# Moving the first self-attention unit's projection and rope into the cross-attention tail, and splitting late weights in the last unit

## The chip, the cores and the metric

The kernel runs as one program on the 8 cores of one Trainium2 chip; each core computes 16 of the 128 batch rows. The metric is the time in device microseconds of the slowest core. Engines are named as in the profile: PE (TensorE), DVE (VectorE), ACT (ScalarE), POOL (GpSimd), SP (the queue that issues all DMAs here).

## The reference, cut to what matters

```python
x = x + cross_attention(layernorm(x), ctx_2048)   # 16 query heads of 128, 4 key/value heads, 257 keys
x = x + self_attention(layernorm(x))              # 32 query heads of 64, 8 key/value heads, rope, causal, 32 tokens
x = x + ffn(layernorm(x))                         # 704 wide, silu gate, top 2 of 8 low-rank experts

# inside self_attention
q, k, v = x @ Wq.T + bq, x @ Wk.T + bk, x @ Wv.T + bv
q, k = apply_rope(q), apply_rope(k)               # [x1*cos - x2*sin, x2*cos + x1*sin]
scores = (q @ k.T) * SCALE * key_weights          # one weight for each head
out = softmax(where(causal, scores, -inf)) @ v
y = out @ Wo.T + bo
```

x is (128, 32, 256) in float32, the context (128, 257, 256).

## The kernel before

A core holds its 16 rows of 32 tokens as 4 tiles of 128 tokens by 256 (`sb_x`). Every float32 operand of a large product is split into a float16 high and a float16 low part, and a product is three matmuls (high x high, low x high, high x low). Three blocks run one after the other, with a barrier between them: `cross_attention`, `self_attention`, `feed_forward`. In a block each engine has its program written out by hand; engines meet only at semaphores. `BankCount` works out, from a written order of PSUM uses, which of the ring's banks each use gets and how many fills and reads come before it.

**Weights.** `WeightStream` loads each weight piece in float32 (SP, `load`, L126), makes the high part on ACT (`high`, L135) and the low part on DVE (`low`, L141: the staged piece times a scale minus the high part, so two inputs from SBUF). Three staging buffers turn over: a load waits until an earlier piece's low part is done. The first 16 pieces are split during cross-attention, among them the self-attention's `Wqkv`. The other 17 (four of the self-attention's `Wo`, the router's `Wr`, `A`, four of gate and up, `Bg`, `Bu`, three of `Wd`, two of `Ad`) are shared out over the self-attention's stages -1 to 7, about two to a stage; `Bd` follows in the feed-forward.

**Cross-attention** goes over rows j = 0 to 15 in a pipeline: step j projects row j's keys and values, scores row j-1 and sums row j-2. The steps behind row 15 are the tail. In step 16 (`t == tiles`, `i == 0`) row 15 is scored; DVE makes 1/sum (`p_scl`, L677), and POOL multiplies the probabilities by it (`p_f`, L393). In step 17 (`i == 1`) PE turns row 15's probabilities (L772), ACT and DVE split them (`late`, L435, L561), PE sums values (L840, L844), ACT and DVE split the sum (L517, L750); DVE then makes `rot_q` (L758), the rope's cosine and sine times the head weights, two operations of 128x2048. In step 18 (`i == 2`) PE applies `Wo` for the last tile (48 matmuls, L780) and DVE adds it to x (L697). That ends the block.

**Self-attention** goes over 8 units, a unit being half of the heads of a tile (16 query and 4 key/value heads, 1536 columns of `Wqkv` in three chunks M0, M1, M2). Stage t projects and ropes unit t+1, scores unit t and sums unit t-1. Projection and rope of a unit: 18 matmuls 128x512 (L1316); DVE adds the biases (L1166); POOL multiplies the swapped queries with the sine (`a_qks`, L1045, two operations) and the queries with the cosine (`a_qkc`, L1058); DVE does the same for the keys (L1206, L1208) and adds the two products (L1244); ACT makes the high parts (L1134, L1139), DVE and POOL the low parts (L1290, L1073); PE turns them (L1309), ACT and DVE copy them out (L1086, L1111, L1216), and PE scores (L1391, L1396). Values go through DRAM (`v_rows`). In ACT's program of a stage the pieces' high parts stand behind the split of the sum (L1120) and ahead of the exponential (L1128); in DVE's the low parts of the stage before stand between the bias of M1 and that of M2. At the block's start SP loads the rope table, the last 1024 columns of the biases, the output bias, and the first two pieces.

**Feed-forward** begins with the layer norm of all four tiles and waits for every weight piece but `Bd`.

The lines of ACT and DVE that stand between the stages' own work:

```python
for n in pieces.get(t, ()):
    stream.high(act, n)           # ACT, ahead of the exponential of unit t
...
for n in pieces.get(t - 1, ()):
    stream.low(dve, n)            # DVE, between the biases of M1 and M2
```

## Time and profile before

| | |
|---|---|
| median of 3 runs | 545.06 us (543.82 to 546.7) |
| profiled execution | 544.75 us |
| its span, slowest core (5) | 542.2 us; the cores lie between 535.8 and 542.2 |
| cross-attention | 0 to 299.1 us |
| self-attention | 299.1 to 467.4 us |
| feed-forward | 467.4 to 542.2 us |

The span runs from the first to the last instruction of the slowest core; 2.55 us of the execution's time lie around it. All stretches below are of core 5. Views name an instruction by its line in the kernel, its engine and output<-inputs; "x2" behind a row means that two instructions stand in it, with the time from the first one's start to the last one's end.

### The profile page before, as it was taken

Reading aid. Unit: us, or ns where it says so; the run is one execution under the profiler, and the core shown is the slowest. Engines: PE = TensorE matmul, PEld = TensorE weight load, DVE = VectorE, ACT = ScalarE, POOL = GpSimd, SP = SyncE. Lnnn points to the kernel's source line nnn. Section 1 sums busy time; section 2 is a strip of 40 time slices with the busy share of each in tenths; the row PEclk is TensorE's granted clock in tenths of the full one; section 3 lists DMA queues with packets and bytes.
Section 4 is the critical chain, followed back from the end, with each engine's and each line's share of the span. In section 5 each row is a group of like instructions: output and inputs, shape, how many; then the busy total and the mean of one; then the engine's idle time right before and its main releaser. Section 6 shows DMA issues by size and latency. Waiting matters only on the chain. (4 is left out here: it accounts for less than half of the span.)

```text
span 542.2 us, 8645 instructions; the slowest of 8 cores (535.8 to 542.2 us)
## 1 busy us (share of the span) xinstructions
PE 411.0 (76%) x3070; PEld 250.6 (46%) x3070; DVE 375.6 (69%) x730; ACT 289.3 (53%) x754; POOL 245.6 (45%) x242
## 2 busy tenths in 40 slices
PE   2665889889887998989967546767776575489994
PEld 0223446546655575656646123444444354344542
DVE  4767788977588857877554487977989954375232
ACT  3454477766576576775540144556645655135540
POOL 1191467542583445634230475658645731305540
PEclk9897999999999999999986965988978967689997
DMA  8814112210110030000000431123202210000001
GB/s 243 235 17 122 59 60 61 60 61 20 41 60 22 7 113 19 5 2 10 0 1 0 132 108 32 37 64 83 84 20 60 59 33 0 12 1 0 1 0 39
DMA packets 18970, 26.87 MB, mean 50 GB/s; under 512 B 2800, under 2 KB 13520, under 8 KB 18656
## 3 DMA queue, kind: packets, MB, share of 16 engines
q1 hardware_dynamic: 18928, 26.33, 16.8%
q8 instruction: 24, 0.39, 0.3%
q14 instruction: 18, 0.15, 0.1%
HBM read 24.52 MB, written 1.80 MB: 49 GB/s over the span
## 5 line engine op out<-in xcount | busy, mean ns | idle before, releaser
L780 PE MATMUL proj<-wkv_hl,c_hl 128*128 128x512 f16 x384 | 93.3, 385 | 10.9 <-DVE k_b L566 5.0
L424 ACT ACTIVATE k_sq<-k_b 128x128 f16<-128x128 f32 x128 | 37.9, 298 | 52.3 <-DVE k_b L566 52.3
L780 PEld LDWEIGHTS proj<-wkv_hl,c_hl 128*128 128x128 f16 x384 | 36.1, 99 | 51.0 <-issue 10.4
L393 POOL TENSOR_TENSOR p_f<-p_f,p_scl 128x1028 f32<-128x1028 f32 x16 | 38.6, 2413 | 44.7 <-DVE p_scl L677 44.7
L1316 PE MATMUL a_proj<-a_wqkv,nT 128*128 128x512 f16 x144 | 40.6, 433 | 12.8 <-DVE nT L1269 6.9
L1536 POOL TENSOR_TENSOR m_h<-m_hf,m_h 128x512 f16<-128x512 f32 (+1 forms) x18 | 21.2, 1192 | 34.4 <-ACT m_h L1565 34.3
L494 ACT ACTIVATE p_f<-s_n,s_min 128x257 f32<-128x257 f32 x64 | 31.9, 501 | 7.2 <-DVE s_min L654 7.2
L780 PE MATMUL proj<-wq_hl,nT 128*128 128x512 f16 x96 | 25.7, 423 | 9.9 <-DVE wq_hl L141 5.3
L819 PE MATMUL score<-kT,qT 128*128 128x257 f16 x192 | 27.7, 281 | 6.4 <-DVE s_min L654 5.0
L1063 POOL TENSOR_TENSOR a_s<-a_s,a_pscl 128x512 f32<-128x512 f32 x8 | 9.1, 1141 | 51.7 <-DVE a_pscl L1260 51.7
L362 POOL TENSOR_SCALAR k_ms<-k_ss 128x8 f32<-128x8 f32 x16 | 3.1, 197 | 63.6 <-ACT k_sq L424 63.5
L561 DVE TENSOR_TENSOR late<-turn,late 128x512 f16<-128x512 f32 x32 | 20.7, 687 | 15.5 <-ACT late L435 15.5
L561 DVE TENSOR_TENSOR kT<-turn,kT 128x512 f16<-128x512 f32 x32 | 20.7, 688 | 15.5 <-ACT kT L435 15.5
L1664 DVE TENSOR_TENSOR m_hf<-m_up,m_sg 128x512 f32<-128x512 f32 (+1 forms) x18 | 12.1, 688 | 26.1 <-PE m_up L1744 10.9
L1316 PEld LDWEIGHTS a_proj<-a_wqkv,nT 128*128 128x128 f16 x144 | 14.7, 109 | 32.9 <-issue 8.3
L1045 POOL TENSOR_TENSOR a_qks<-a_qk,a_rot_q 128x512 f32<-128x512 f32 x16 | 27.2, 1720 | 5.5 <-DVE a_qk L1166 5.5
L1337 PE MATMUL a_proj<-a_wo,a_oT 128*128 128x256 f16 x192 | 28.9, 321 | 0.7 <-DVE a_oT L1223 0.7
L772 PE MATMUL turn<-ident,p_f 128*128 128x128 f32 (+1 forms) x136 | 20.6, 288 | 8.2 <-DVE kT L561 5.2
L364 POOL TENSOR_TENSOR k_r<-k_ms,minus_half 128x8 f32<-128x8 f32 x16 | 26.2, 1638 | 1.3
L373 POOL TENSOR_TENSOR c_hl<-c_in,c_hl 128x512 f16<-128x512 f32 x16 | 19.7, 1232 | 15.4 <-ACT c_hl L444 14.9
L840 PE MATMUL sum<-late,v_hl 128*128 128x128 f16 x384 | 25.4, 225 | 1.6 <-DVE late L561 1.6
L654 DVE CUSTOM_DVE_ANT_0 s_n<-score,mask_all 128x257 f32<-128x257 f32 x64 | 24.4, 420 | 1.2 <-PE score L819 1.2
(237 smaller groups left out, 1076.5 us busy)
## 6 DMA issues: line engine op xcount, KB each, us to landing
c_in<-in_ctx SPq DMA_DIRECT2D x16, 256.0 KB, 2.7
w_stage<-in_a_Wqkv SPq DMA_DIRECT2D x6, 512.0 KB, 4.3
w_stage<-in_Wo SPq DMA_DIRECT2D x4, 512.0 KB, 5.3
w_stage<-in_a_Wo SPq DMA_DIRECT2D x4, 512.0 KB, 6.9
a_v<-v_rows SPq DMA_DIRECT2D x32, 64.0 KB, 2.2
w_stage<-in_Wq SPq DMA_DIRECT2D x3, 512.0 KB, 8.0
biases<-in_bq SPq DMA_DIRECT2D x1, 1024.0 KB, 13.1
biases<-in_a_b SPq DMA_DIRECT2D x1, 1024.0 KB, 6.0
```

The source lines that it names most:

```text
L364: pool.tensor_tensor(k_r[:], k_ms[:], w["minus_half"][:, 0:KT * XKV], ALU.pow).then_inc(k_rs, 1)
L393: pool.tensor_tensor(p_f[:], p_f[:], p_scl[:].unsqueeze(2).broadcast_to([P, XKV, SE]), ALU.mult).then_inc(p_nd, 1)
L424: act.activation(k_sq[:, c, k * XD:(k + 1) * XD], k_b[:, c, k * XD:(k + 1) * XD], ACT.Square, accum_out=k_ss[:, c * XKV + k:c * XKV + k + ...
L494: ins = act.activation(p_fs[(j - 1) % 2][:, k, :], s_n[:, k, :], ACT.Exp, bias=s_min[:, k:k + 1], scale=-1.0, accum_out=p_sum[:, k:k + 1])
L561: dve.tensor_tensor(out, src(bank_t[turns.bank(t, i, name)][:]), high, ALU.subtract).then_inc(t_read, 1)
L654: dve.tensor_tensor_reduce(out=s_n[:, k, :], in0=bank_s[k % 2][:], in1=w["mask"][:], scale=-(XD ** -0.5), scalar=3e38, op0=ALU.add, op1=AL ...
L780: ins = pe.matmul(out[0:a.shape[-1], 0:b.shape[-1]], a, b, start=(n == 0), stop=(n == len(terms) - 1))
L819: ins = pe.matmul(bank_s[k % 2][:], qT[:, x, k, b].rearrange("p g s -> p (g s)"), kT[(i - 1) % 2][:, y, k, :], start=(n == 0), stop=(n == 2))
L840: pe.matmul(bank_o[:, k, :], v_hl[b][:, x, c, k * XD:(k + 1) * XD], pT[:, y, k, c, :], start=(k == 0 and c == 0 and n == 0), stop=False)
L1045: pool.tensor_tensor(qk_s[u % 2][:, 0:UH, a, :], qk[u % 2][:, 0:UH, 1 - a, :], w["rot_q"][:, 1, heads, a * ROT:(a + 1) * ROT], ALU.mult).t ...
L1316: ins = pe.matmul(out[:, 0:b.shape[-1]], a, b, start=(n == 0), stop=(n == len(terms) - 1))
L1337: ins = pe.matmul(bank_m[projs.bank(t, 0, "W")][:, 0:HID], oT[u % 2][:, a, n, g].rearrange("p b s -> p (b s)"), w["Wo"][:, b, (half(u) * U ...
```

## The change

1. **Unit 0's projection and rope in the cross tail.** In step 17 PE computes chunks A0 and A1 of unit 0's 1536 columns ahead of the turns of row 15, and A2 ahead of the turn of its last key and the sums. DVE adds the biases of A0 and A1 at the start of step 17, that of A2 and the keys' three rope products after the copy of the last key's probabilities, ahead of row 15's low part of the sum (L750). POOL does the three query products after A1's bias. DVE adds the products in step 18 ahead of the add to x. The self-attention's code for a unit's projection and rope now starts with unit 1 (`fresh(u)`); for unit 0 only the high and low parts are left at the block's start.
2. **`rot_q`** moves from DVE's end of step 17 to step 16, behind `p_scl` and ahead of row 14's low part (L750). Its table is loaded one step earlier.
3. **A buffer** `bridge` (128x4096 float32) is shared: `q_sq`, `k_b` and `k_n` in cross-attention, unit 0's `a_qk`, `a_qkc`, `a_qks` from the tail on (and those of every even unit), the output bias, and `sg`, `ds`, `df` in the feed-forward.
4. **Weight pieces.** The last 7 (`Bg`, `Bu`, three of `Wd`, two of `Ad`) are loaded into `Wqkv`'s space once unit 7's projection is done (stage 6), each into a place of its own. ACT makes three high parts in stage 7 ahead of the exponential, one behind the two copies of the probabilities, and three in stage 8; DVE makes all 7 low parts in stage 8, three ahead of unit 7's split of the sum and four behind it. The other 10 go to stages -1, -1, 0, 0, 1, 2, 3, 4, 5, 5. Stage -1's high parts on ACT move behind the unit's own work. `Bd` is staged in `Wqkv`'s space too.

```diff
@@ cross_attention
-        k_b = sb("k_b", [P, KT, XKV * XD])
+        k_b, k_n = (w["bridge"][:, 2048 + n * 1024:3072 + n * 1024]... for n in range(2))
-        q_sq = sb("q_sq", [P, XH * XD])
+        q_sq = w["bridge"][:, 0:XH * XD]
+        a_qk, a_qkc, a_qks = (... for ap in bridged(w["bridge"]))
+            out += ["A0", "A1", "A2"] if i == 1 and t == tiles else []
-                    if t == tiles and i == 0:
+                    if t == tiles - 1 and i == 3:
                         sp.wait_ge(c_lo, rows)
                         sp.dma_start(rot, ...); sp.dma_start(kw, ...)
@@ POOL, step 17
+                        pool.wait_ge(m_read, projs.emptied(t, 1, "A1"))
+                        pool.wait_ge(rot_qd, 1)
+                        for a in range(2):
+                            pool.tensor_tensor(a_qks[:, 0:UH, a, :], ...).then_inc(a_cd, 1)
+                        pool.tensor_tensor(a_qkc[:, 0:UH]..., ALU.mult).then_inc(a_cd, 1)
@@ DVE, start of step 17
+                        dve.wait_ge(w["a_bias_in"], 16)
+                        for c in range(2):
+                            bias_a(t, i, c, a_qk[:, 8 * c:8 * c + 8]..., slice(0, 512)).then_inc(m_read, 1)
@@ DVE, behind p_scl, ahead of L750
+                    if t == tiles and i == 0:
+                        dve.wait_ge(rot_in, 2 * 16)
+                        ... the two rot_q products of L758 ...
+                    if t == tiles and i == 1:
+                        bias_a(t, i, 2, ...) twice
+                        dve.wait_ge(m_read, projs.emptied(t, i, "A2"))
+                        ... two a_qks products and one a_qkc product of the keys ...
+                    if t == tiles and i == 2:
+                        dve.wait_ge(a_link, 1)
+                        dve.wait_ge(a_cd, 3)
+                        dve.tensor_tensor(add_to, add_to, add_from, ALU.add)
@@ PE, step 17
+                        pe.wait_ge(stream.low_done, AFTER_CROSS)
+                        project_a(0)
+                        project_a(1)
...
+                        project_a(2)
@@ self_attention
+        fresh = lambda u: has(u) and u > 0
-        pieces = stream.shares(AFTER_CROSS, len(stream.pieces), range(-1, units))
+        pieces = stream.shares(AFTER_CROSS, late, (-1, -1, 0, 0, 1, 2, 3, 4, 5, 5))
+                if t == units - 2:
+                    sp.wait_ge(m_fill, projs.filled(t, 0, "M2"))
+                    for n in range(LATE_PIECES):
+                        stream.load(sp, late + n)
@@ ACT
+                if t == units:
+                    for n in range(4, 7):
+                        stream.high(act, late + n)
+                if t == units - 1:
+                    for n in range(3):
+                        stream.high(act, late + n)
...
+                    if t == units - 1:
+                        stream.high(act, late + 3)
...
+                if t == -1:
+                    for n in pieces.get(t, ()):
+                        stream.high(act, n)
@@ DVE
+                if t == units:
+                    dve.wait_ge(p_lo, units)
+                    for n in range(3):
+                        stream.low(dve, late + n)
...
+                if t == units:
+                    for n in range(3, 7):
+                        stream.low(dve, late + n)
```

## Rows read from the trace of the kernel before

**Rows 1.** The profile's page: the span, and the engines' busy time and share.

```profile
span 542.2 us, 8645 instructions; the slowest of 8 cores (535.8 to 542.2 us)
PE 411.0 (76%) x3070; PEld 250.6 (46%) x3070; DVE 375.6 (69%) x730; ACT 289.3 (53%) x754; POOL 245.6 (45%) x242
```

**Rows 2.** Busy time and granted clock by stretch: tail, start of self-attention, one later stage.

```profile
core 5: us, PE busy (x) PEld busy (x) DVE busy (x) ACT busy (x) POOL busy (x), PEclk, DMA share, GB/s
281.10:290.66 9.56, 4.77 (x42) 3.84 (x40) 2.86 (x7) 2.28 (x4) 2.43 (x4) 0.71 0.00 0
290.66:299.10 8.44, 7.69 (x48) 5.75 (x48) 4.76 (x3) 0.00 (x0) 0.00 (x0) 0.72 0.00 0
299.10:323.90 24.80, 11.06 (x60) 5.25 (x60) 17.20 (x26) 8.93 (x13) 16.32 (x16) 0.84 0.47 131
```

**Rows 3.** Timeline of the cross tail: start, duration, instruction [idle before <-releaser].

```profile
280.94 0.17 DVE L677 TENSOR_SCALAR p_scl<-p_inv 128x4 f32<-128x4 f32 x1
281.19 1.90 POOL L393 TENSOR_TENSOR p_f<-p_f,p_scl 128x1028 f32<-128x1028 f32 x1 [5.73 <-DVE p_scl L677]
283.14 1.09 PE L772 MATMUL turn<-ident,p_f 128*128 128x128 f32 x8 [1.80 <-POOL p_f L393]
284.62 1.29 DVE L561 TENSOR_TENSOR late<-turn,late 128x512 f16<-128x512 f32 x2 [1.91 <-ACT late L435]
290.52 4.48 DVE L758 TENSOR_TENSOR a_rot_q<-c_in 128x2048 f32<-128x2048 f32 x2
290.66 7.69 PE L780 MATMUL proj<-wo_hl,late 128*128 128x256 f16 x48 [1.42 <-DVE late L750]
299.14 2.75 PE L1316 MATMUL a_proj<-a_wqkv,nT 128*128 128x512 f16 x12 [0.79 <-PEq L150]
```

**Rows 4.** Timeline of DVE and POOL after the `p_scl` at 101.63 us.

```profile
101.71 1.22 DVE L141 SCALAR_TENSOR_TENSOR a_wqkv<-w_stage,a_wqkv 128x1024 f16<-128x1024 f32 x1
102.85 1.99 DVE L687 TENSOR_SCALAR n_x<-x_all,n_ag,n_r 128x256 f32<-128x256 f32 x1
...
101.89 2.80 POOL L393 TENSOR_TENSOR p_f<-p_f,p_scl 128x1028 f32<-128x1028 f32 x1 [2.42 <-DVE p_scl L677]
```

**Rows 5.** Timeline of the self-attention's start, to unit 0's scores.

```profile
302.79 1.29 DVE L1166 SCALAR_TENSOR_TENSOR a_qk<-a_proj,biases 128x512 f32<-128x512 f32 x2 [3.97 <-DMA a_rot<-in_rope]
304.23 2.48 POOL L1045 TENSOR_TENSOR a_qks<-a_qk,a_rot_q 128x512 f32<-128x512 f32 x2 [3.10 <-DVE a_qk L1166]
307.25 2.35 POOL L1058 TENSOR_TENSOR a_qkc<-a_qk,a_rot_q 128x1024 f32<-128x1024 f32 x1
309.41 1.06 ACT L135 ACTIVATE a_wo<-w_stage 128x1024 f16<-128x1024 f32 x1 [3.17 <-DMA w_stage<-in_a_Wo]
310.67 1.06 ACT L135 ACTIVATE a_wo<-w_stage 128x1024 f16<-128x1024 f32 x1 [0.20 <-DMA w_stage<-in_a_Wo]
320.65 2.57 DVE L1208 TENSOR_TENSOR a_qkc<-a_qk,a_rot 128x256 f32<-128x256 f32 x1
323.94 0.61 PE L1391 MATMUL a_score<-a_causal,a_ident_b 128*128 128x512 bf16 x1 [6.67 <-DVE a_qT L1217]
```

**Rows 6.** DMA issues: median us from issue to landing.

```profile
biases<-in_a_b SPq DMA_DIRECT2D x1, 512.0 KB, 6.7
p_f<-in_Wv SPq DMA_DIRECT2D x1, 512.0 KB, 14.4
```

**Rows 7.** Timelines of POOL and DVE in stages 4 and 6, around the low parts.

```profile
406.39 3.72 DVE L141 SCALAR_TENSOR_TENSOR f_B<-w_stage,f_B 128x704 f16<-128x704 f32 x2
...
407.44 3.80 POOL L1045 TENSOR_TENSOR a_qks<-a_qk,a_rot_q 128x512 f32<-128x512 f32 x2
...
440.45 1.96 POOL L1068 TENSOR_TENSOR a_p<-a_s,a_p 128x512 f16<-128x512 f32 x1 [0.74 <-ACT a_p L1147]
```

**Rows 8.** Timelines of the last unit: ACT's exponential, DVE's split of the sum.

```profile
451.80 0.63 ACT L1128 ACTIVATE a_s<-a_s 128x512 f32<-128x512 f32 x1 [2.23 <-DVE a_s L1235]
...
460.97 0.69 DVE L1223 TENSOR_TENSOR a_oT<-a_sum,a_oT 128x512 f16<-128x512 f32 x1 [5.72 <-ACT a_oT L1120]
```

More of the change, by code:

```diff
@@ L96, in __init__ @@
         self.first_stage = []
+        self.apart, self.late_in = {}, [ctx.enter_context(nc.semaphore(f"w_late_in{n}")) for n in range(3)]
         self.high_done, self.low_done = (ctx.enter_context(nc.semaphore(n)) for n in ("w_high_done", "w_low_done"))
@@ L114, in staged @@
         rows, *free = src.shape
+        if n in self.apart:
+            flat = self.apart[n][0][0:rows, 0:int(np.prod(free))]
+            return flat.rearrange("p (a b) -> p a b", a=free[0]) if len(free) == 2 else flat
         flat = self.stage[n % self.SLOTS][0:rows, 0:int(np.prod(free))]
@@ L159, in cross_attention @@
         c_hl = [sb(f"c_hl{n}", [P, 2, DK, LAST], F16) for n in range(C_RING)]
-        k_b = sb("k_b", [P, KT, XKV * XD])
+        k_b, k_n = (w["bridge"][:, 2048 + n * 1024:3072 + n * 1024].rearrange("p (c n) -> p c n", c=KT) for n in range(2))
         k_sq = sb("k_sq", [P, KT, XKV * XD], F16)
@@ L918, with bridged @@
 UCHUNKS = UCOLS // 512
+def bridged(bridge):
+    size = (UH + UK) * AD
+    return [bridge[:, n * size:(n + 1) * size] for n in range(3)]
 def rotation(nc, ctx):
@@ L984, in order_m @@
         def order_m(t, i):
-            out = [f"M{n}" for n in range(UCHUNKS)] if has(t + 1) else [None] * UCHUNKS
+            out = [f"M{n}" for n in range(UCHUNKS)] if fresh(t + 1) else [None] * UCHUNKS
             return out + (["W"] if has(t - 1) else [None])
@@ L1157, in tile @@
                     act.activation(n_hl[:, 0], n_x[:], ACT.Copy).then_inc(n_hi, 1)
+                if t == -1:
+                    for n in pieces.get(t, ()):
+                        stream.high(act, n)
             over_units(act, tile)
@@ L1343, in tile @@
             def tile(t):
-                if has(t + 1):
+                if fresh(t + 1):
                     u = t + 1
@@ L1437, in ffn_weights @@
     }
+LATE_PIECES, LATE_SIZE = 7, 768
 def add_ffn_pieces(stream, io, w):
```

116 lines of the change are left out of this document (76 added, 40 removed).

## The prediction

> **What bounds the kernel now.** I read the page, the windows by stage, and then the timelines of the tail and of the self-attention's start, because the page's chain of waits reaches back only into the feed-forward. No engine is full: PE works 76% and DVE 69% of the span [rows 1]. So time is latency: in the tail PE is busy 4.77 of 9.56 us ahead of the last output projection, and in the first 24.8 us of self-attention 11.06 us [rows 2]. In the tail the chain is `p_scl`, POOL's `p_f`, turns, split, sums, split, output projection [rows 3]. DVE's 4.48 us of `rot_q` lie wholly under that projection [rows 3]. In the self-attention's start DVE first waits 3.97 us for a table, and unit 0's rope then runs through DVE, POOL, DVE, ACT, POOL in turn, so that its scores start at 323.94, 24.8 us after the block does at 299.1 [rows 5].
>
> **A port that DVE and POOL share.** At 101.7 DVE starts a low part just ahead of POOL's `p_f`. That takes 2.80 us where the tail's takes 1.90, and DVE's next operation, 128x256, takes 1.99 us because it stands until `p_f` ends [rows 3, 4]. So operations of DVE and POOL on SBUF run one after the other. The Trainium skill has this as a lock (SBUF — State Buffer, "Who interferes with whom"): the second to issue blocks until the first ends, for a DVE operation with two SBUF inputs against a POOL operation that reads SBUF. It speaks against this change, which puts such pairs side by side twice in the tail; without the lock my term for `rot_q` would be 1.9 us less. The rows agree with the lock.
>
> **Part 1: the tail, +4.8 us.** `rot_q` now starts right behind `p_scl` at 281.1, together with `p_f`. Port time in series is 4.48 + 1.90 [rows 3], so DVE is free at 287.5, whichever goes first. Its table, loaded a step earlier, costs nothing: its issue waits only for the last context split, long over. Behind `rot_q` stand row 14's low part of the sum, 0.65 us, and the biases of A0 and A1, 1.29 us (the row at 302.79) [rows 5]. Row 15's split starts at 289.4 and not at 284.62 [rows 3]: +4.8. PE's A0 and A1, 2.75 us [rows 3], run from 281.35 to 284.1, under the late `p_f` (turns at 285.2), so they cost nothing; without that cover they would hold the turns for 1.0 us (284.1 against 283.14). A2, half as much, waits for DVE to read A0 (288.7) and ends at 290.2, ahead of the sums: nothing.
>
> From row 15's split to the output projection it took 290.66 - 284.62 = 6.0 us [rows 3], which gives 295.4. A second path meets it: POOL starts on unit 0 behind A1's bias at 289.4 and needs 2.48 + 2.35 us [rows 5], to 294.3. DVE's three key products (0.28, 0.28, 0.41 us) ask for the port in between. At 320.65 such a product of 0.41 us took 2.57 us behind POOL's cosine product [rows 5]. So DVE is free only at about 294.9, and row 15's low part, queued behind them, ends at 295.5. PE's projection waits for it: +4.8 us, by both paths. DVE's addition in step 18 (1.5 us) lies under the projection.
>
> The projection took 7.69 us at a mean granted clock of 0.72 [rows 2, 3]. At full clock that is 7.69 x 0.72 = 5.5 us, at half 11.1. PE gets 18 more matmuls in the tail but also longer gaps, so I keep 7.69, and both ends for the range. The block ends at 303.9, not 299.1. Bounds: +2.6 to +8.2.
>
> **Part 2: the self-attention's start, -6.6 us.** Times now count from the block's start. Unit 0 needs only its parts: ACT's highs and DVE's and POOL's lows, a handful of operations of 0.4 to 2 us, are through by about 5. What comes next is late. DVE's bias of unit 1's M0 needs the bias table, issued at 0.4 and landing 6.7 us later [rows 6], at 7.1; POOL's sine and cosine products follow, 8.4 to 13.3. ACT is held by the two `Wo` pieces, which land at 10.3 and 11.5 (309.41 and 310.67 less 299.1) [rows 5] and are now in its program ahead of unit 0's key copy: highs end at 12.6. DVE's two low parts (1.22 us each, rows 4) stand behind POOL's cosine product until 13.3 and end at 15.8. Then the bias of M2 (0.75), key products (1.0) and query copies (0.75): unit 0's scores at 18.2. ACT arrives alike: the value's high part behind M2's bias at 16.5, then two copies to 18.1. Before it was 24.8: -6.6. Bounds: if POOL is out of the way DVE is there 1.9 us earlier, -8.2 with ACT's share; if the next two `Wo` pieces, whose highs stand ahead of the exponential, come late too, -4.
>
> What prices this term is the loads. The skill gives about 358 GB/s between HBM and SBUF as the planning figure (SBUF — State Buffer, "Summary: rules for kernel authors"). By that, as an estimate, the block's first 1.7 MB would be in after some 5 us, and the sum would be about 5 us lower. The stretch moves 131 GB/s on the average with the queues 47% busy [rows 2], and the second piece is in at 11.5, so the sum goes by the rows.
>
> **Part 3: fewer splits by stage, -2.5 us.** Stages 2 to 4 lose one low part each, stage 7 both; 5 keeps two. A low part costs mainly through the port: in stage 5's start two of them took 3.72 us and stretched POOL's sine products to 3.80 instead of 2.48 [rows 5, 7]. Half of that hides behind PE, whose M2 ends 0.7 us ahead of DVE's second low part, so one fewer is worth 0.5 to 0.6 us at three stages (1.7). In unit 7's stage POOL's low part of the probabilities took 1.96 us beside two small low parts, 1.16 without them, and PE's turns wait for it [rows 7]: 0.8. The seven late ones go where DVE waits: three (2.7 us) into the 5.7 us it idles in stage 8 ahead of the sum's split [rows 8], four (2.2 us) under the last projection. If that cover fails they cost 4.9 us. ACT's three highs (2.3 us) fill the 2.23 us of idling ahead of the last exponential [rows 8] plus the 0.3 us of the piece that leaves. SP's seven loads wait for unit 7's M2; queued behind them on SP is only the store of unit 7's values, which is ready later, when its low part is made behind unit 6's softmax. `bridge` and the moved `Bd` cost nothing: nothing waits for either. Bounds: 0 to -4.
>
> **Sum.** +4.8 - 6.6 - 2.5 = -4.3 us on the profiled execution's own 544.75: 540.4. That execution lies 0.3 us below the median of 545.06, so 540.5 stands for both.
>
> **Rivals.**
> - *The output projection runs at full clock* (A0 to A2 keep PE busy): -2.2 us, 538.2, and less if DVE's key products slip in between POOL's. For it: PE has 4.1 us more work in a stretch where it was half idle. Against it: the new gaps ahead of A2 and the projection are over 2 us, and the clock was granted at 0.71 over gaps of 1.8 and 1.6 us [rows 2, 3].
> - *The start's gain is lost in queue order*: the highs ahead of unit 0's key copy and ahead of its exponential hold ACT, and the start gains 4 us or less; with the half clock in the tail nothing is left. 543 to 546. For it: 3.17 us of ACT's idling at 309.41 is already such a wait [rows 5].
> - *Slower: the `Wo` pieces land later.* Before, nothing of unit 0's way to kT stood behind them; now each microsecond of their landing is one of the kernel. The first took about 9 us from its issue. At the 14.4 us of the kernel's own start [rows 6] it is +5.4: 545.8, slower. It decides from 4.3 us later, and passes 0.5% at 7.
> - *The loads land sooner*, all within 5 us of the block's start: DVE's and POOL's work alone then puts the scores near 13.2 and not 18.2, 535.4. Against it: 11.5 us in this trace [rows 5]. The skill's figure in part 2 would give this.
> - *The late splits hit the last unit*: exponential or sum wait for highs, +1 to +3 us: 541.5 to 543.5.
>
> **Chances.** The forecast, with the last rival, 0.49 (538 to 543); full clock or freer port 0.18 (535 to 539); loads sooner 0.03; gain lost 0.21; slower by the landing 0.09. The range that leaves out no more than 2 in 10 is 535.5 to 545.8. What a measurement of this kernel can tell from no change is about 0.5%, 2.7 us: faster (below 542.3) 0.66, same 0.25, slower 0.09.
>
> **What the profile would show.** Tail: `rot_q`'s two operations behind `p_scl` with `p_f` at about 4 us or the second `rot_q` at about 4; row 15's split at 289.4; projection at 295.4; block start near 304. Self-attention: unit 0's scores 18.2 us behind the block's start, with DVE's low parts at 11.4 to 15.8 behind POOL; ACT idle until 10.3. Stages 2, 4, 5 shorter by half a microsecond. Last stage: no wait for exponential or sum that a split ended. I am wrong if `rot_q` and `p_f` overlap freely, or if ACT does not wait for the `Wo` pieces.

## The result, and the profile after

The changed kernel takes 538.07 us (median of 6 runs, 535.82 to 538.57), the kernel before on the same chip 545.25 us (6 runs, 543.82 to 546.7). The ratio is 0.9865, with a 95% interval of 0.9841 to 0.9888: faster by 7.2 us, where the forecast was 4.6 us and a time of 540.5. The profiled execution took 537.78 us. In some executions of every kernel some cores run at a lower granted clock and take longer: the medians are over all executions of a kernel, the ratios leave such executions out, and the means of the marks leave such cores out (cores 0, 1, 4 and 5 of `e8_filled_gap`, 6 and 7 of `e11_changed_again`).

The page of the changed kernel, which answers to [rows 1]:

```profile
span 535.1 us, 8646 instructions; the slowest of 8 cores (528.0 to 535.1 us)
PE 412.8 (77%) x3070; PEld 250.8 (47%) x3070; DVE 377.4 (71%) x730; ACT 288.6 (54%) x754; POOL 245.2 (46%) x242
```

Busy times stayed within 2 us on each engine. What changed is how long engines wait for each other, so the ledger goes by marks on the path: `p_scl` of row 15, the first matmul of the last output projection, the first instruction of the self-attention block, the first score matmul of unit 0 and of unit 7, and the first instruction of the feed-forward. Distances in us:

```
                            slowest core             mean of 8 cores     forecast
                          before  after  change    before  after change   change
p_scl to projection         9.72  14.28   +4.56      9.78  14.29  +4.51    +4.8
projection to block         8.44   7.65   -0.79      7.11   6.96  -0.15     0
block to unit 0's scores   24.84  18.33   -6.51     24.23  17.05  -7.18    -6.6
unit 0's to unit 7's      124.57 120.16   -4.41    122.84 119.28  -3.56    -2.5
unit 7's to feed-forward   18.90  18.83   -0.07     18.75  18.69  -0.06     0
sum                                       -7.22                   -6.44    -4.3
```

From the feed-forward's start to the end it takes 74.8 us on the slowest core in both kernels, and `p_scl` itself stands 0.13 us later there. The slowest core is core 5 before and core 6 after.

The windows of the same stretches as in [rows 2], in the changed kernel (busy time and count of each engine, granted clock, share of the DMA queues, GB/s):

```profile
core 6: us, PE busy (x) PEld busy (x) DVE busy (x) ACT busy (x) POOL busy (x), PEclk, DMA share, GB/s
281.23:295.35 14.12, 8.80 (x59) 4.45 (x58) 12.84 (x16) 2.28 (x4) 11.13 (x7) 0.87 0.00 0
295.35:303.00 7.65, 6.90 (x48) 5.36 (x48) 1.77 (x2) 0.00 (x0) 0.00 (x0) 0.80 0.00 0
303.00:321.30 18.30, 8.00 (x42) 4.01 (x42) 13.51 (x18) 6.81 (x11) 10.47 (x13) 0.75 0.62 164
```

In the tail DVE was busy 2.86 of 9.56 us and is now busy 12.84 of 14.12. Part of that is waiting: `rot_q` took 4.48 us alone [rows 3] and takes 6.20 here, so a wait for the shared port stands inside the time of the operation that waits. The timeline of that tail, which answers to [rows 3]:

```profile
281.07 0.17 DVE L707 TENSOR_SCALAR p_scl<-p_inv 128x4 f32<-128x4 f32 x1
281.15 6.20 DVE L727 TENSOR_TENSOR a_rot_q<-c_in 128x2048 f32<-128x2048 f32 x2
281.32 3.88 POOL L403 TENSOR_TENSOR p_f<-p_f,p_scl 128x1028 f32<-128x1028 f32 x1 [5.15 <-DVE p_scl L707]
281.42 2.76 PE L828 MATMUL proj<-a_wqkv,nT 128*128 128x512 f16 x12
285.26 1.09 PE L820 MATMUL turn<-ident,p_f 128*128 128x128 f32 x8 [1.08 <-POOL p_f L403]
285.27 2.14 POOL L407 CAST p_end<-p_f 128x4 f16<-128x4 f32 x1
287.27 0.68 DVE L804 SCALAR_TENSOR_TENSOR late<-sum,late 128x512 f16<-128x512 f32 x1
287.88 1.27 DVE L591 SCALAR_TENSOR_TENSOR bridge<-proj,biases 128x512 f32<-128x512 f32 x2
288.61 2.74 PE L828 MATMUL proj<-a_wqkv,nT 128*128 128x512 f16 x6 [2.25 <-DVE bridge L591]
289.07 1.27 DVE L580 TENSOR_TENSOR late<-turn,late 128x512 f16<-128x512 f32 x2
289.23 2.48 POOL L424 TENSOR_TENSOR bridge<-bridge,a_rot_q 128x512 f32<-128x512 f32 x2 [1.41 <-DVE bridge L591]
291.66 2.35 POOL L426 TENSOR_TENSOR bridge<-bridge,a_rot_q 128x1024 f32<-128x1024 f32 x1
292.50 1.86 DVE L736 TENSOR_TENSOR bridge<-bridge,c_in 128x128 f32<-128x128 f32 x2
294.61 0.68 DVE L804 SCALAR_TENSOR_TENSOR late<-sum,late 128x512 f16<-128x512 f32 x1
295.35 6.90 PE L828 MATMUL proj<-wo_hl,late 128*128 128x256 f16 x48 [1.99 <-DVE late L804]
```

The first half of `rot_q`, POOL's `p_f` and the second half run one after the other: the two rows end at 287.35, 6.20 us after the start, where their port times add up to 6.38. POOL's next operation, a cast of 128x4, stands behind the second half for 2.14 us. Row 15's split starts at 289.07, and the low part at the end of the chain (L804) waits in DVE's program behind key products that wait for POOL's cosine product. Not every DVE operation waits: row 15's split (L580), which reads one operand from PSUM, takes 1.27 us beside POOL's sine product, and took 1.29 us in the kernel before [rows 3].

The start of self-attention, which answers to [rows 5]:

```profile
305.71 2.20 DVE L1351 TENSOR_SCALAR a_n<-x_all,a_ag,a_r 128x256 f32<-128x256 f32 x1 [1.84 <-POOL a_r L1132]
310.85 1.29 DVE L1260 SCALAR_TENSOR_TENSOR a_qk<-a_proj,biases 128x512 f32<-128x512 f32 x2 [1.46 <-issue]
312.22 2.48 POOL L1125 TENSOR_TENSOR a_qks<-a_qk,a_rot_q 128x512 f32<-128x512 f32 x2 [3.11 <-DVE a_qk L1260]
312.37 1.06 ACT L143 ACTIVATE a_wo<-w_stage 128x1024 f16<-128x1024 f32 x1 [4.00 <-DMA w_stage<-in_a_Wo]
313.46 5.62 DVE L149 SCALAR_TENSOR_TENSOR a_wo<-w_stage,a_wo 128x1024 f16<-128x1024 f32 x2 [1.32 <-ACT a_wo L143]
313.67 1.06 ACT L143 ACTIVATE a_wo<-w_stage 128x1024 f16<-128x1024 f32 x1 [0.24 <-DMA w_stage<-in_a_Wo]
314.67 3.32 POOL L1138 TENSOR_TENSOR a_qkc<-a_qk,a_rot_q 128x1024 f32<-128x1024 f32 x1
321.33 0.61 PE L1492 MATMUL a_score<-a_causal,a_ident_b 128*128 128x512 bf16 x1 [5.02 <-DVE a_qT L1309]
```

The block starts at 303.00. ACT takes the two `Wo` pieces 9.4 and 10.7 us later, DVE's two low parts take 5.62 us instead of 2 x 1.22 [rows 4] because they share the port with POOL, and unit 0's scores start 18.3 us after the block.

Later stages, which answer to [rows 7]: the one low part left ahead of unit 5's scores, with POOL's sine products, and POOL's low part and PE's turns in unit 7's stage, where no low part of a weight is left.

```profile
401.07 1.84 DVE L149 SCALAR_TENSOR_TENSOR f_wgu<-w_stage,f_wgu 128x704 f16<-128x704 f32 x1
402.12 3.14 POOL L1125 TENSOR_TENSOR bridge<-bridge,a_rot_q 128x512 f32<-128x512 f32 x2
434.61 1.15 POOL L1148 TENSOR_TENSOR a_p<-a_s,a_p 128x512 f16<-128x512 f32 x1 [0.74 <-ACT a_p L1235]
436.49 0.62 PE L1410 MATMUL a_turn<-ident,a_p 128*128 128x128 f16 x8 [1.32 <-ACT a_p L1242]
```

The last unit, which answers to [rows 8]:

```profile
442.23 1.49 ACT L143 ACTIVATE f_B<-a_wqkv 128x704 f16<-128x704 f32 x2
443.59 0.86 ACT L143 ACTIVATE f_WdT<-a_wqkv 128x768 f16<-128x768 f32 x1
444.77 0.63 ACT L1216 ACTIVATE a_s<-a_s 128x512 f32<-128x512 f32 x1 [0.31 <-DVE a_s L1336]
449.66 1.69 DVE L149 SCALAR_TENSOR_TENSOR f_B<-a_wqkv,f_B 128x704 f16<-128x704 f32 x2 [1.65 <-POOL a_p L1148]
453.94 0.69 DVE L1320 TENSOR_TENSOR a_oT<-a_sum,a_oT 128x512 f16<-128x512 f32 x1 [1.72 <-ACT a_oT L1201]
454.78 4.75 PE L1438 MATMUL a_proj<-a_wo,a_oT 128*128 128x256 f16 x24 [0.66 <-DVE a_oT L1320]
455.42 1.01 DVE L149 SCALAR_TENSOR_TENSOR f_WdT<-a_wqkv,f_WdT 128x512 f16<-128x512 f32 x2
```

ACT's three high parts end at 444.45, and the exponential still has 0.31 us of idling ahead of it that DVE's `a_s` ended. DVE still waits 1.72 us for ACT ahead of the sum's split, and four low parts lie under the projection.

### The profile page after: what moved, and what is told of

The parts are those of the page before. It is cut to its first block and busy times, and to the rows that moved or that the text cites. A ratio compares the mean times of both kernels' runs of the same rounds, so it can differ in the third digit from the quotient of the medians.

```text
span 535.1 us, 8646 instructions; the slowest of 8 cores (528.0 to 535.1 us)
## 1 busy us (share of the span) xinstructions
PE 412.8 (77%) x3070; PEld 250.8 (47%) x3070; DVE 377.4 (71%) x730; ACT 288.6 (54%) x754; POOL 245.2 (46%) x242
## 5 line engine op out<-in xcount | busy, mean ns | idle before, releaser
L828 PE MATMUL proj<-wkv_hl,c_hl 128*128 128x512 f16 x384 | 97.2, 398 | 8.1 <-DVE bridge L585 3.1
L443 ACT ACTIVATE k_sq<-bridge 128x128 f16<-128x128 f32 x128 | 37.8, 298 | 52.6 <-DVE bridge L585 52.6
L403 POOL TENSOR_TENSOR p_f<-p_f,p_scl 128x1028 f32<-128x1028 f32 x16 | 40.6, 2538 | 44.2 <-DVE p_scl L707 44.2
L1417 PE MATMUL a_proj<-a_wqkv,nT 128*128 128x512 f16 x126 | 33.5, 414 | 10.3 <-DVE nT L1370 5.8
L580 DVE TENSOR_TENSOR kT<-turn,kT 128x512 f16<-128x512 f32 x32 | 20.7, 688 | 15.2 <-ACT kT L454 15.2
L1438 PE MATMUL a_proj<-a_wo,a_oT 128*128 128x256 f16 x192 | 30.5, 332 | 0.7 <-DVE a_oT L1320 0.7
L1770 DVE TENSOR_TENSOR m_hf<-m_up,bridge 128x512 f32<-128x512 f32 (+1 forms) x18 | 12.1, 688 | 26.0 <-PE m_up L1850 10.9
L580 DVE TENSOR_TENSOR late<-turn,late 128x512 f16<-128x512 f32 x32 | 20.6, 685 | 13.1 <-ACT late L454 13.1
L1438 PEld LDWEIGHTS a_proj<-a_wo,a_oT 128*128 128x128 f16 x192 | 22.4, 119 | 7.1 <-issue 0.9
L585 DVE SCALAR_TENSOR_TENSOR bridge<-proj,biases 128x512 f32<-128x512 f32 x32 | 21.3, 685 | 5.5 <-PE proj L828 5.0
L828 PE MATMUL proj<-wo_hl,late 128*128 128x256 f16 x192 | 23.1, 284 | 2.0 <-DVE late L804 2.0
L1417 PEld LDWEIGHTS a_proj<-a_wqkv,nT 128*128 128x128 f16 x126 | 12.3, 104 | 25.8 <-DVE nT L1370 6.4
```

The costliest lines, as they stand in the source:

```text
L403: pool.tensor_tensor(p_f[:], p_f[:], p_scl[:].unsqueeze(2).broadcast_to([P, XKV, SE]), ALU.mult).then_inc(p_nd, 1)
L443: act.activation(k_sq[:, c, k * XD:(k + 1) * XD], k_b[:, c, k * XD:(k + 1) * XD], ACT.Square, accum_out=k_ss[:, c * XKV + k:c * XKV + k + ...
L580: dve.tensor_tensor(out, src(bank_t[turns.bank(t, i, name)][:]), high, ALU.subtract).then_inc(t_read, 1)
L585: dve.scalar_tensor_tensor(out=k_b[:, c, :], in0=bank_m[projs.bank(*at_step(t, i, f"K{c}"), f"K{c}")][:], scalar=1 / WS, in1=w["bk"], op0= ...
L828: ins = pe.matmul(out[0:a.shape[-1], 0:b.shape[-1]], a, b, start=(n == 0), stop=(n == len(terms) - 1))
L1417: ins = pe.matmul(out[:, 0:b.shape[-1]], a, b, start=(n == 0), stop=(n == len(terms) - 1))
```

## The experiments

The ratio of each run is to the kernel before, measured beside it on the same chip. The marks of all kernels, as means over the 8 cores in us (four cores in `e8_filled_gap`, six in `e11_changed_again`):

```
                            p_scl to    to block  to unit 0's  unit 0 to 1  p_scl to
                            projection            scores       interval     feed-forward
before                         9.78       7.11      24.23        17.96        182.7
changed                       14.29       6.96      17.05        17.87        176.3
e1_tail_only                  14.20       6.97      17.43        18.53        180.9
e2_splits_only                 9.68       7.64      24.40        17.76        179.5
e3_no_rotq_in_tail            10.05       7.06      16.89        17.85        171.9
e4_half_rotq                  12.00       7.59      17.19        18.38        175.7
e5_early_loads                14.40       6.58      15.60        18.26        175.2
e6_early_loads_lows_later     14.35       7.40      13.86        20.32        176.3
e7_early_lows_half            12.00       7.46      13.86        20.47        174.1
e8_filled_gap                 14.21       6.17      17.89        18.10        176.8
e9_best                       12.00       7.69      13.86        18.83        172.9
e10_best_keys_behind          10.44       6.17      13.82        18.76        169.6
e11_changed_again             14.32       6.71      17.19        18.32        176.9
```

**e1_tail_only and e2_splits_only: each half of the change alone.** `e1_tail_only` keeps unit 0's projection and rope in the tail and gives the weight pieces back to the stages:

```diff
-        pieces = stream.shares(AFTER_CROSS, late, (-1, -1, 0, 0, 1, 2, 3, 4, 5, 5))
+        pieces = stream.shares(AFTER_CROSS, len(stream.pieces), range(-1, units))
-                if t == units - 2: ... stream.load(sp, late + n)
-                ... the late high and low parts
```

> The changed kernel without its part 4: the 17 pieces are shared out over stages -1 to 7 as before, in the ring of three buffers; unit 0's projection and rope stay in the cross tail. If the parts add up as worked out (tail +3.8 us, start of self-attention -7.2 us on the mean of the cores, splits -3.6 us): 3.4 us faster than before, 541.8 us, a block start 3.8 us later, scores of unit 0 some 17 us behind it, and stages 1 to 7 as long as before (18.0, 18.1, 16.3, 18.7, 18.0, 18.1, 15.7 us). Rival: the shorter stages come with the earlier start and not with the splits; then the stages are short here too and the time is near 538.

`e2_splits_only` is the kernel before with the new shares, the seven late pieces in `Wqkv`'s space and their splits:

```diff
@@ the kernel before
-        pieces = stream.shares(AFTER_CROSS, len(stream.pieces), range(-1, units))
+        pieces = stream.shares(AFTER_CROSS, late, (-1, -1, 0, 0, 1, 2, 3, 4, 5, 5))
+                if t == units - 2: ... stream.load(sp, late + n)
+                ... the late high and low parts
```

> The kernel before with part 4 alone: seven late pieces into Wqkv's space, one piece a stage from stage 1 to 4, two in stage 5; unit 0 stays in the self-attention. If the parts add up: 3.6 us faster than before, 541.7 us, tail and start unchanged, stages shorter by 0.5 us where one low part leaves and by 1.2 us where two leave. Rival: the low parts' cost hides behind unit 0's late start, and here the gain is under 1.5 us.

Measured: 541.78 us, ratio 0.9941 [0.9921, 0.9961], and 542.07 us, ratio 0.9939 [0.9917, 0.996]. Each half is worth 0.6% and they add up to nearly what both give (1.2% of 1.35). In the marks `e1_tail_only` gains 2.5 us up to unit 0's scores and loses 0.6 in the interval behind them; `e2_splits_only` gains 3.8 us from unit 0's scores to the feed-forward (141.6 to 137.8). By the marks the splits are thus worth more than the 2.5 us of the forecast; the ratio's interval (2.2 to 4.5 us) does not tell the two apart. By interval from unit 0's scores to unit 7's, the changed kernel saves 0.1, 0.55, 0.75, 0.5, 0.5, 0 and 1.2 us, and `e2_splits_only` the same within 0.15. In the four intervals from unit 1 to unit 5 one low part of two is left, and in the last none. In `e1_tail_only` these intervals are as long as in the kernel before within 0.1 us (18.11, 16.26, 18.82, 18.06 and, into unit 7's scores, 15.60), so the rival that the shorter stages come with the earlier start is out.

**e3_no_rotq_in_tail: what of the tail's price is `rot_q`.** The two products are made behind step 18's addition, under the output projection. POOL can then not wait for them, so unit 0's query products read the table before it is new: this kernel leaves out the rope of unit 0's queries, with the same instructions on the same data sizes.

```diff
-                    if t == tiles and i == 0:
-                        ... the two rot_q products
-                        pool.wait_ge(rot_qd, 1)
                         dve.tensor_tensor(add_to, add_to, add_from, ALU.add)
+                        ... the two rot_q products
```

> The changed kernel with both rot_q operations moved back to step 18, under the output projection; unit 0's queries are multiplied with what stands in rot_q before, so this kernel leaves the rope of unit 0's queries out. It prices rot_q in the tail. If the port is held in turn (1.9 us of p_f and 4.5 us of rot_q in series) and then the cover of A0 and A1 is gone: p_f is back at 1.9 us, the turns of row 15 start when A1 ends, 1.0 us later than before the change, row 15's split starts near 285.6 and not at 289.1, and the kernel is 3.5 us faster than the changed one, near 534.6. Rival: another wait (POOL's products of unit 0, the granted clock) sets the projection's start, and it is under 1.5 us faster.

Measured: 534.84 us, ratio 0.981 [0.9784, 0.9835]. From `p_scl` to the projection it takes 10.05 us, 0.3 more than in the kernel before, although A0 to A2, their biases and the rope are all in the tail. So nearly the whole of the tail's price is `rot_q` on the port, 4.2 us of 4.5. The time was forecast at 534.6.

**e4_half_rotq: only unit 0's half of `rot_q` early.** The half of the table that unit 0's query heads need (128x1024, two products) is made behind `p_scl`, the other half behind step 18's addition.

```diff
-                            ins = dve.tensor_tensor(w["rot_q"][:, n], ...)
+                        make_rot_q(slice(0, UH)).then_inc(rot_qd, 1)
                         dve.tensor_tensor(add_to, add_to, add_from, ALU.add)
+                        make_rot_q(slice(UH, AH))
```

> The changed kernel with rot_q of heads 0 to 15 alone in step 16 (all that unit 0 needs) and heads 16 to 31 in step 18 behind the addition, under the output projection. Two operations of 128x1024 in step 16, 2.3 us and not 4.5: row 15's split and the projection start 2.2 us sooner, 535.9 us. Rival: as in the run without rot_q, if POOL's chain or the clock sets the projection's start, under 1 us.

Measured: 537.85 us, ratio 0.9853 [0.9826, 0.9881]: no faster than the changed kernel, though the 2.3 us of port time did come off the stretch ahead of the projection (14.29 to 12.00). The timeline of core 1 of this kernel, from the key products on:

```profile
288.28 3.04 DVE L741 TENSOR_TENSOR bridge<-bridge,c_in 128x128 f32<-128x128 f32 x2
291.57 0.68 DVE L810 SCALAR_TENSOR_TENSOR late<-sum,late 128x512 f16<-128x512 f32 x1
292.31 7.08 PE L834 MATMUL proj<-wo_hl,late 128*128 128x256 f16 x48 [2.97 <-DVE late L810]
```

The sum's high part was ready at 289.98, the low part L810 started at 291.57, behind two key products of 128x128 that took 3.04 us. PE's gap ahead of the projection is 2.97 us, and the projection takes 7.08 us; on seven of eight cores it took 6.84 to 7.08. So 0.6 us went into the projection, 0.1 into the start, 0.5 into the interval behind unit 0's scores (18.38) and 0.4 into later ones. The marks keep 0.6 us (176.3 to 175.7), and the ratios agree with that (0.9865 to 0.9853), though their intervals don't tell it from nothing. The parts behind the projection are no larger than what two executions of one kernel differ by (`e11_changed_again`), so where the 2.3 us went is shown for the 0.6 us of the projection alone.

**e5_early_loads: are the loads the price of the start?** The two `Wo` pieces and the bias table for the later units are loaded in cross-attention's step 15, ahead of the tail.

```diff
                         sp.dma_start(kw, ...)
+                        sp.wait_ge(stream.low_done, AFTER_CROSS)
+                        ... the two a_Wo pieces into the stage ...
+                        sp.wait_ge(k_end, rows)
+                        sp.dma_start(w["a_b"][:, AQ:AQKV], ...).then_inc(stream.kv_bias_in, 16)
```

> The changed kernel with the last 1024 columns of the biases and the first two Wo pieces loaded in cross-attention's step 15 and not at the self-attention's start; nothing else moves. Theory A, the port of DVE and POOL sets the start: in the changed kernel the two low parts of Wo took 5.6 us and not 2.4, between POOL's three products; early data lets them start sooner, but the same 8 us of port time stand between the bias of M1 and unit 0's scores. Scores at 16 us behind the block's start and not 17 to 18.3, kernel 1 us faster than the changed one, near 537. Theory B, the loads set it: scores at 13 to 14 us, 3.5 us or more faster, near 534.5.

Measured: 537.04 us, ratio 0.986 [0.9812, 0.9909]; unit 0's scores 15.60 us after the block's start, near the 16 us of theory A and not the 13 to 14 of theory B, where "the loads land sooner" had 13.2. It is 15.60 on every core, where the changed kernel has 15.8 to 18.4 by core. DVE's and POOL's rows of this kernel:

```profile
312.80 3.41 DVE L150 SCALAR_TENSOR_TENSOR a_wo<-w_stage,a_wo 128x1024 f16<-128x1024 f32 x2
312.95 4.38 POOL L1132 TENSOR_TENSOR a_qks<-a_qk,a_rot_q 128x512 f32<-128x512 f32 x2 [1.56 <-DVE a_qk L1267]
316.91 2.92 DVE L1305 TENSOR_TENSOR a_qks<-a_qk,a_rot 128x128 f32<-128x128 f32 x2
```

ACT made both high parts 5.3 us after the block's start, one behind the other, with no wait for a load. The intervals of the ratios do not tell this run, nor the next three, from the changed kernel (0.9865), so what they show is read from the marks. What is left of the start is the port: the two low parts lie between POOL's sine products and stretch them from 2.48 to 4.38 us, and the key products wait for POOL in turn.

**e6_early_loads_lows_later: the low parts behind the query copies.** As `e5_early_loads`, with three `Wo` pieces among the early loads, and in stage 0 the low parts behind DVE's copies of unit 0's queries.

```diff
+                if t != 0:
                     for n in pieces.get(t - 1, ()):
                         stream.low(dve, n)
                     dve.tensor_copy(qT[u % 2][:, 1], src[:, 1]).then_inc(t_read, 1)
+                if t == 0:
+                    ... the same low parts
```

> As the run before, with three Wo pieces loaded early, and DVE's two low parts of stage 0 moved behind unit 0's query copies, so that POOL's products have the port. Theory A: scores at 14 us behind the block's start, 3 us or more sooner than in the changed kernel; the low parts cost 1 us of it after the scores; 2 to 2.5 us faster than the changed kernel, near 535.8. Theory B: no faster than the run before.

Measured: 536.79 us, ratio 0.9846 [0.981, 0.9881]. Unit 0's scores now start 13.86 us after the block, but the next interval is 20.32 us instead of 17.87. The sine products and the next wait in the same execution:

```profile
312.48 2.48 POOL L1132 TENSOR_TENSOR a_qks<-a_qk,a_rot_q 128x512 f32<-128x512 f32 x2 [1.56 <-DVE a_qk L1267]
318.54 2.34 DVE L150 SCALAR_TENSOR_TENSOR a_wo<-w_stage,a_wo 128x1024 f16<-128x1024 f32 x2
323.85 1.06 ACT L144 ACTIVATE a_wo<-w_stage 128x1024 f16<-128x1024 f32 x1 [5.98 <-DMA w_stage<-in_a_Wo]
```

The sine products are back at 2.48 us. ACT then idles 5.98 us for the fourth `Wo` piece, whose high part stands ahead of unit 0's exponential in ACT's program. This is the rival "the start's gain is lost in queue order", met one stage further on.

**e7_early_lows_half: e4 and e6 together.** The edits are those two.

> The run before with rot_q of heads 0 to 15 alone in step 16 and the rest under the output projection. If the tail's 2.3 us, which the trace of the half rot_q showed up to the projection's start, reach the end here, it is 2 us faster than the run before, near 533.8; if the granted clock behind the shorter tail gives them back as it did there (0.8 us left of 2.3), 0.8 us.

Measured: 539.2 us over all seven executions and 535.55 over the four that the ratio counts, ratio 0.9828 [0.9789, 0.9868]. The marks add up (12.00, 7.46, 13.86) and are 2.2 us below those of the run before; the medians of the executions that the ratios count are 1.2 us apart (536.79 to 535.55), between the 2 and the 0.8 of the expectation, and the intervals don't tell them apart. The wait of stage 0 is still there (20.47).

**e8_filled_gap: PE kept busy ahead of the projection.** Sixteen matmuls into a free bank are added to the changed kernel behind row 15's sums; they compute nothing that is used.

```diff
                         ins.then_inc(o_fill, 1)
+                    if t == tiles and i == 1:
+                        pe.wait_ge(s_read, XKV * rows)
+                        for n in range(16):
+                            pe.matmul(bank_s[n % 2][:, 0:256], ..., start=True, stop=True)
```

> The changed kernel with 16 matmuls 128x256 without use on PE behind row 15's sums, where PE otherwise stands 2.1 us ahead of the output projection. In the changed kernel this projection took 6.2 us on some cores and 7.8 on others. If PE's idling ahead of it lets the clock fall, it takes 6.2 us or less on all cores here, block start 0.8 us sooner on the mean, and the time of the slowest core falls by 1 us; if the clock is set by more than this gap, nothing changes or it gets slower by what the matmuls hold up.

Measured: 537.64 us, ratio 0.9866 [0.9817, 0.9916]. Core 7 of this kernel:

```profile
290.98 1.92 PE L912 MATMUL score<-wkv_hl,c_hl 128*128 128x256 f16 x16
293.12 5.41 PE L828 MATMUL proj<-wo_hl,late 128*128 128x256 f16 x48 [0.23 <-DVE late L804]
```

With gaps of 0 to 1.1 us the projection takes 5.41 us, and the block starts 6.16 us after it on all eight cores, against 7.65 to 7.84 on four of eight in the changed kernel. (These distances are the 6.2 and 7.8 us of the expectation; the projection itself took 5.41 us on four cores there and 6.90 to 7.08 on the others.) The 1 us forecast for the slowest core isn't seen: from `p_scl` to the feed-forward it is 176.8 us against 176.3, as the 0.8 us gained at the projection stands against 0.8 more up to unit 0's scores, which come 16.8 to 19.2 us after the block by core. That stretch differs as much between the cores of the changed kernel, and the interval of the ratio, 5.4 us wide, could hide 0.8 us, so whether this clock reaches the time stays open.

**e9_best: e7, with stage 0's high parts behind unit 0's exponential.**

```diff
-                if has(t):
+                if has(t) and t > 0:
                     ... stream.high(act, n)
-                if t == -1:
+                if t in (-1, 0):
                     ... stream.high(act, n)
```

> The run with early loads, low parts behind the copies and half rot_q, and ACT's high parts of stage 0 at that stage's end, so that the exponential of unit 0 no longer waits for the fourth Wo piece. In the run before, unit 0's scores came 13.9 us behind the block's start (17.05 in the changed kernel), but the stage to unit 1's scores took 20.3 to 20.5 us and not 17.9, with ACT idle 6 us until that piece landed. If that wait is what took the gain back, the stage takes 18.5 us here and the kernel is 1.8 us faster than the run before and some 5 us faster than the changed one, near 533. Rival: DVE's two low parts behind the copies are what lengthens the stage; then it stays near 20.

Measured: 533.57 us, ratio 0.9782 [0.9767, 0.9797]. The interval behind unit 0's scores falls from 20.47 to 18.83, by 1.6 us, so the wait for the fourth piece was most of what lengthened it. The last 1.0 us over the changed kernel's 17.87 is not explained by this run.

**e10_best_keys_behind: the key products behind row 15's low part.** As `e9_best`, with DVE's three key products moved behind L804.

```diff
-                        dve.wait_ge(m_read, projs.emptied(t, i, "A2"))
-                        ... two a_qks products and one a_qkc product of the keys
                         ... row 15's low part of the sum ... .then_inc(o_read, 1)
+                        ... the same wait and the three products
```

> The run e9_best with DVE's three key products of unit 0 in step 17 moved behind row 15's low part of the sum. In the half rot_q run PE stood 3.0 us ahead of the output projection, since that low part is queued behind key products that wait for POOL's port, and the projection then took 7.1 us and not 5.4. If so, the projection starts 1.6 us sooner here (10.4 us behind p_scl and not 12.0), with a gap of 1.4 us ahead of it, and takes 5.4 us on more cores: block start 1.6 to 3 us sooner, kernel near 531. Rival: the addition of step 18 then waits for POOL and DVE and delays the block's end instead.

Measured: 530.26 us, ratio 0.9743 [0.9705, 0.978]. This beats both kernels. Its tail:

```profile
283.38 4.06 DVE L734 TENSOR_TENSOR a_rot_q<-c_in 128x1024 f32<-128x1024 f32 x2
283.55 2.82 POOL L411 TENSOR_TENSOR p_f<-p_f,p_scl 128x1028 f32<-128x1028 f32 x1 [5.64 <-DVE p_scl L715]
293.00 0.69 DVE L812 SCALAR_TENSOR_TENSOR late<-sum,late 128x512 f16<-128x512 f32 x1 [1.76 <-ACT late L544]
293.61 0.85 DVE L819 TENSOR_TENSOR bridge<-bridge,c_in 128x128 f32<-128x128 f32 x2
293.75 5.41 PE L844 MATMUL proj<-wo_hl,late 128*128 128x256 f16 x48 [1.41 <-DVE late L812]
```

The low part now waits for ACT and nothing else, the key products take 0.85 us instead of 3.04, PE's gap is 1.41 us, and the projection takes 5.41 us on all eight cores. From `p_scl` to the projection it is 10.44 us in the mean, 0.7 more than in the kernel before. The windows of this core's tail and projection:

```profile
283.47:293.75 10.28, 7.50 (x60) 4.18 (x58) 8.52 (x13) 2.28 (x4) 8.64 (x7) 1.00 0.00 0
293.75:299.95 6.20, 5.41 (x48) 4.64 (x49) 5.24 (x7) 0.02 (x1) 0.40 (x2) 1.00 0.00 0
```

The clock is granted in full over both on all eight cores of this execution; in the changed kernel it is so on two, and core 6 had 0.87 and 0.80. Of the 6.7 us between the marks of this kernel and of the changed one (176.3 to 169.6) the tail gives 3.9, the projection 0.8 and the start 3.2, and the intervals behind take 1.1 back.

**e11_changed_again: the changed kernel beside e9 and e10**, with no edit.

> The changed kernel itself, unaltered, beside the two other runs on the same chip, to compare them with it: 0.9865 of before, 537.9 us, tail from p_scl to projection 14.3 us, unit 0's scores 17.05 us behind the block's start on the mean of the cores.

Measured: 538.63 us, ratio 0.9869 [0.9851, 0.9886], as in the first measurement. Against it `e10_best_keys_behind` is 1.3% faster. In this execution unit 0's scores stand 17.19 us behind the block (17.05 in the other) and the next interval is 18.32 (17.87): up to there, differences of half a microsecond between marks of one execution each are not to be read. The four intervals from unit 1 to unit 5 repeat better: in all kernels with the new shares they are 17.6 to 17.7, 15.6 to 16.0, 18.2 to 18.3 and 17.5 to 17.6 us.

## Why the prediction was right, and where it was off

The forecast was 540.5 us with a range of 535.5 to 545.8, the time is 538.07. The port, both paths of the tail and the size of the start held. Off were the time of the output projection, the count of stages that lose a low part, PE's clock in unit 7's stage, and the sentence on what prices the start.

- **The port (held).** `rot_q` and `p_f` end at 287.35, where the forecast had 287.5. The Trainium skill describes an exclusive lock between DVE operations with two SBUF inputs and POOL operations that read SBUF (SBUF — State Buffer, "Who interferes with whom"); the rows agree, with 6.20 us for 4.48 + 1.90.
- **The tail up to the projection (held).** Forecast +4.8, measured +4.56 (+4.51 in the mean). Row 15's split starts at 289.07 for 289.4, the projection at 295.35 for 295.4. Both paths were there: the split behind `rot_q`, and L804 behind the key products. `e3_no_rotq_in_tail` shows `rot_q` as the price, and that A0 to A2 cost 0.3 us at most (10.05 for 9.78).
- **The projection's 7.69 us (a size).** It took 6.90 at a granted clock of 0.80, so the tail's sum is +3.8 and not +4.8 on the slowest core. The same 48 matmuls take 5.41 us on four cores of the changed kernel and 6.90 to 7.08 on the others. In the kernel before, four cores took 5.41 us as well and the others 6.75 to 7.69; the prediction had looked at core 5 alone. The mean hardly moved (7.11 to 6.96), so this 0.8 us is mostly which core is the slowest. The rival "the output projection runs at full clock" didn't come about on the slowest core, though its 538.2 us is next to the measured 538.07: that agreement is chance, since the gain came from the stages. On all cores the full clock was there only in `e8_filled_gap` and `e10_best_keys_behind`.
- **The start (the size held, what prices it only in part).** Forecast -6.6 and scores at 18.2 us, measured -6.5 and 18.33 (-7.2 and 17.05 in the mean). DVE's bias came at 7.85 us for 7.1, ACT's high parts at 9.4 and 10.7 for 10.3 and 11.5, DVE's low parts from 10.5 to 16.1 for 11.4 to 15.8. But "what prices this term is the loads" is half of it: with the loads ahead of the tail the scores stood at 15.60, not 13.2, and it took the low parts off POOL's port to reach 13.86 (`e5_early_loads`, `e6_early_loads_lows_later`). Of the 3.2 us between 17.05 and 13.86 each is worth about half in the mean; on the slowest core the loads are worth 2.7 us (18.33 to 15.60). The rival "the loads land sooner" promised too much: its 13.2 us is near what the start takes with the low parts out of the way, which early loads alone don't do.
- **The splits by stage (the step that failed).** "Worth 0.5 to 0.6 us at three stages (1.7)" and 0.8 in unit 7's stage made -2.5. The trace has four intervals that are shorter by 0.55, 0.75, 0.5 and 0.5 us (2.3), and the one into unit 7's scores by 1.2; the sum is -3.6 in the mean (-4.4 on the slowest core), and -3.8 in `e2_splits_only`. The price of one low part was right and the number of stages was not. A piece's low part is made one stage after its high part, so the single pieces of stages 1 to 4 leave one low part in stages 2 to 5, and it is stage 6 that keeps two; the sum had "stages 2 to 4" and "5 keeps two" (the prediction's list of signs, in turn, names 2, 4 and 5). In unit 7's stage POOL's low part fell from 1.96 to 1.15 us on every core, the 0.8 of the forecast. The other 0.4 is PE's clock, which the sum had at nothing. In the kernel before, unit 6's scores took 1.50 us and the 16 turns of unit 6's probabilities 1.95, both at a granted clock of 0.50 on all eight cores. In the changed kernel the scores take 1.25 us on six cores (0.74 to 0.85) and the turns 1.53 on four (1.00), which is 0.4 in the mean. Here are the turns of the kernel before, and those of core 0 of the changed kernel, one of the four where they did not get shorter:

```profile
443.13 1.95 PE L1309 MATMUL a_turn<-ident,a_p 128*128 128x128 f16 x16 [2.12 <-ACT a_p L1152]
435.44 1.95 PE L1410 MATMUL a_turn<-ident,a_p 128*128 128x128 f16 x16 [1.00 <-ACT a_p L1242]
```

- **The late pieces (held).** Exponential and sum wait for DVE's `a_s` and for ACT's sum, as before, and unit 7's scores to the feed-forward take the same 18.8 us. The rival of the late splits didn't come about.
- **Lost in queue order, slower by the landing.** Neither came about in the changed kernel: the pieces were taken 9.4 and 10.7 us after the block's start, sooner than the 10.3 and 11.5 of the forecast. The first of the two rivals is real all the same: in `e6_early_loads_lows_later` the interval behind the start grew by 2.4 of the 3.2 us gained, and moving the high parts off the wait gave 1.6 of them back (`e9_best`).

In sum: the slowest core has 1.0 us less in the tail than forecast and 1.9 us more gain in the stages, which is the 2.9 us between -4.3 and -7.2. Both err the same way, and the time lies at the very edge of the 538 to 543 that the prediction gave its own forecast. (From the median of 545.06 the sum of -4.3 gives 540.8; the 540.5 is nearer to the profiled execution.) What stays open is how much of the projection's clock reaches the time (`e8_filled_gap`).

## What to carry to other kernels

Where POOL works on SBUF and DVE's operations take all their large operands from SBUF, count their time as one queue (DVE's operations with an operand in PSUM did not wait here), and order each engine's program so that nothing on the path stands behind an operation that will wait for that port: a smaller product ahead of `p_f`, key products and low parts behind what the path waits for, and loads a block earlier together gave as much again as the whole change (538.6 to 530.3). When an early transfer or a shorter operation brings nothing, look one stage further on for the wait that took it back (here a load ahead of the exponential in ACT's program). And count the stages that an edit touches from the trace, one by one, before multiplying.

## What the runs showed of the hardware

- The same 48 matmuls of the output projection take 5.41 us at a granted clock of 1.00, or 6.75 to 8.27 us with part of them at 0.50, by core and kernel. With a PE gap of 2.97 us ahead of it, it takes 6.84 to 7.08 us on seven of eight cores in `e4_half_rotq` and 7.08 to 8.18 on six in `e9_best`; with 1.41 us, 5.41 on all eight in `e10_best_keys_behind`, whose tail has PE busy 7.50 of 10.28 us, but only on four of eight in the kernel before, where PE is busy 4.77 of 9.56 us [rows 2]. On cores 3 and 7 of the changed kernel a gap of 2.97 us was followed by 5.41 us too. So neither the gap alone nor the work ahead of it alone decides. The same holds of the six A2 matmuls: behind a gap of 2.25 us they took 2.74 us at a granted clock of 0.50 on four cores of the changed kernel, 1.47 at 1.00 on cores 3 and 7, and times between on the other two; behind one of 1.19 us (`e4_half_rotq`) 1.47 on all eight. For one matmul that is 457 and 245 ns, the clock's levels of 1.2 and 2.4 GHz.
- POOL's cast of 128x4 took 2.14 us behind the second half of `rot_q`, and 0.19 in `e3_no_rotq_in_tail`: the port is waited for by the smallest operations too.
- DVE's `a_n` (128x256, one large SBUF operand and two of one column) took 2.20 us beside POOL's `a_qhl` of 2.12 us, and 0.41 us in the other stages, so one large operand is enough to stand behind POOL. The Trainium skill counts `tensor_scalar` among the operations that can take the shared pair (SBUF — State Buffer, "Who interferes with whom"), and the trace agrees.
